# Four reorderings in a six-layer transformer kernel: normalisation, expert sum, value tiles, rotary attention

## The diff under test

At the start of the grouped-query stage the rows are normalised ahead of the first angle step, and the second step comes after the copy of the transposed rows. The experts' sum becomes a tree of four additions in place of one reduction, the first of them after four relus. One value tile moves from the trials to the key units, and the other tiles' places in both move with it, as does ScalarE's copying. In the rotary stage the sums of probabilities stand ahead of the next tile's rotation, the weighed values' bias ahead of the head normalisation, the output projection ahead of the head transposes, and the next-but-one tile's preparation behind the finished rows.

```diff
--- before.py
+++ after.py
@@ -1025,8 +1025,8 @@
     HEADS_PER_STAGE = 4
     STAGES = H // HEADS_PER_STAGE
     LAG = 2 * KV
-    VALUES_BY_UNIT = {2: 0, 5: 1, 9: 2, 15: 3}
-    VALUES_BY_TRIAL = {1: 4, 5: 5, 9: 6, 13: 7, 17: 8, 21: 9, 25: 10, 27: LONE}
+    VALUES_BY_UNIT = {2: 0, 5: 1, 9: 2, 13: 3, 15: 4}
+    VALUES_BY_TRIAL = {2: 5, 7: 6, 12: 7, 17: 8, 21: 9, 25: 10, 27: LONE}
     VALUES_LAST = (LONE + 1, LONE + 2)
     STEPS = PAIRS * len(COLS)
     WINDOW = CUTS[1]
@@ -1477,14 +1477,15 @@
                             low_copy(u - 10)
                         if u == 13:
                             power(2)
+                        if u == 15:
+                            copy_values(3)
                         if u >= 14:
                             low_copy(KV + u - 14)
-                    copy_values(3)
                     power(3)
+                    copy_values(4)
                     low_copy(6)
                     low_copy(7)
                     table_sin(b + 1, True)
-                    copy_values(4)
                     low_copy(8)
                     table_turns(b + 1)
                     copy_values(5)
@@ -1742,15 +1743,15 @@
                     v.wait_ge(stats_done.sem, stats_done.at(0, t + 1))
                     v.sem_inc(paused.sem, 1)
                     v.bn_aggr(ln_mean_var[:, t, :], ln_stats[:, t, :]).then_inc(mean_var_done.sem, 1)
-                v.wait_ge(inv_freq_loaded.sem, inv_freq_loaded.at(0))
-                angle_step(0, 1)
                 v.wait_ge(ln_rstd_done.sem, ln_rstd_done.at(0))
                 for t in range(TILES):
                     v.tensor_scalar(xn_all[:, t, :], x_all[:, t, :], ln_mean_var[:, t, 0:1], ln_rstd[:, t:t + 1],
                                     ALU.subtract, ALU.mult).then_inc(xn_done.sem, 1)
-                angle_step(0, 2)
+                v.wait_ge(inv_freq_loaded.sem, inv_freq_loaded.at(0))
+                angle_step(0, 1)
                 v.wait_ge(turned.sem, turned.at(0, TILES))
                 v.tensor_copy(xnT_all[:, 0, :], pv_ps[:, 0, :]).then_inc(xnT_done[0].sem, 1)
+                angle_step(0, 2)
 
                 def move_head(head):
                     v.wait_ge(head_done.sem, head_done.at(0, head + 1))
@@ -2673,11 +2674,12 @@
                     soft.exponentials(a, t)
                     if t + 1 < TILES:
                         copy_values(t + 1)
+                        soft.copy_turned(a, t)
                         head_power(t + 1)
                     else:
                         experts.exponential(a, 0)
                         experts.power(a, 1)
-                    soft.copy_turned(a, t)
+                        soft.copy_turned(a, t)
                     if t + 2 < TILES:
                         powers(t + 2)
                     elif t + 1 < TILES:
@@ -2783,12 +2785,12 @@
                     soft.tensor(pe, t, K.ident)
                     weigh(t)
                     if t + 1 < TILES:
+                        project_out(t)
                         turn_heads(t + 1)
+                        scores(t + 1)
                     else:
                         experts.turn(pe, 1)
-                    project_out(t)
-                    if t + 1 < TILES:
-                        scores(t + 1)
+                        project_out(t)
                 pe.wait_ge(rows_done.sem, rows_done.at(TILES - 1))
                 for t in range(TILES):
                     experts.tensor(pe, t)
@@ -2903,27 +2905,29 @@
                 for t in range(TILES):
                     soft.peaks(v, t)
                     if t + 1 < TILES:
+                        soft.sums(v, t)
                         rope(t + 1)
+                        add_bias(t)
+                        normalise_heads(t + 1)
+                        if t + 2 < TILES:
+                            N.statistics(v, t + 2)
+                        else:
+                            experts.statistics(v, 0)
+                        copy_heads(t + 1)
+                        finish(t)
+                        if t + 2 < TILES:
+                            prepare(t + 2)
+                        else:
+                            experts.normalise(v, 0)
                     else:
                         experts.copy_turned(v, 0)
                         experts.statistics(v, 1)
-                    soft.sums(v, t)
-                    if t + 1 < TILES:
-                        normalise_heads(t + 1)
-                        copy_heads(t + 1)
-                    else:
+                        soft.sums(v, t)
                         experts.choose(v, 0)
                         experts.normalise(v, 1)
-                    add_bias(t)
-                    if t + 2 < TILES:
-                        N.statistics(v, t + 2)
-                        prepare(t + 2)
-                    elif t + 1 < TILES:
-                        experts.statistics(v, 0)
-                        experts.normalise(v, 0)
-                    else:
+                        add_bias(t)
                         experts.copy_turned(v, 1)
-                    finish(t)
+                        finish(t)
                 experts.hide(v, 0)
                 for t in range(TILES):
                     experts.vector(v, t)
@@ -3031,6 +3035,8 @@
         self.weight_done = S.sig("weight_done")
         self.expert_done = S.sig("expert_done", per=4)
         self.relu_done = S.sig("relu_done", per=8)
+        self.half_done = S.sig("half_done", per=2)
+        self.pair_done = S.sig("pair_done")
         self.mixed_done = S.sig("mixed_done")
         self.y_done = S.sig("y_done")
 
@@ -3099,8 +3105,14 @@
     def mix(self, v, t):
         if t > 0:
             v.wait_ge(self.y_done.sem, self.y_done.at(t - 1))
-        v.wait_ge(self.relu_done.sem, self.relu_done.at(t, 8))
-        v.tensor_reduce(self.mixed[:, :], self.act_out.rearrange("p e d -> p d e"), AX.X, ALU.add).then_inc(self.mixed_done.sem, 1)
+        for first in (0, 4):
+            v.wait_ge(self.relu_done.sem, self.relu_done.at(t, first + 4))
+            v.tensor_tensor(self.act_out[:, first:first + 2, :], self.act_out[:, first:first + 2, :],
+                            self.act_out[:, first + 2:first + 4, :], ALU.add).then_inc(self.half_done.sem, 1)
+        v.wait_ge(self.half_done.sem, self.half_done.at(t, 2))
+        v.tensor_tensor(self.act_out[:, 0:2, :], self.act_out[:, 0:2, :], self.act_out[:, 4:6, :], ALU.add).then_inc(self.pair_done.sem, 1)
+        v.wait_ge(self.pair_done.sem, self.pair_done.at(t))
+        v.tensor_tensor(self.mixed[:, :], self.act_out[:, 0, :], self.act_out[:, 1, :], ALU.add).then_inc(self.mixed_done.sem, 1)
         v.wait_ge(self.mixed_done.sem, self.mixed_done.at(t))
         if t > 1:
             v.wait_ge(self.stored[t % 2].sem, self.stored[t % 2].at(t // 2 - 1))
```

## The computation

```python
x = x + _L0_xattn_ref(...)   # attention over a context of 1601 tokens
x = x + _L0_attn_ref(...)    # gated attention
x = x + _L0_ffn_ref(...)     # top 2 of 8 relu experts       <- touched
x = x + _L1_xattn_ref(...)   # grouped-query attention        <- touched
x = x + _L1_attn_ref(...)    # rotary attention               <- touched
x = x + _L1_ffn_ref(...)     # top 2 of 8 gelu experts

# _L0_ffn_ref
gate_logits = jnp.einsum('nsd,de->nse', x, gate_w) + gate_b
_, top_idx = jax.lax.top_k(gate_logits, K)
all_out = jax.nn.relu(jnp.einsum('nsd,edo->nseo', x, expert_w) + expert_b)
sel = jnp.take_along_axis(all_out, top_idx[..., None], axis=2)
return sel.mean(axis=2)

# _L1_xattn_ref: 16 heads of 128, 4 key/value heads, 1601 + 64 keys
q = _rope(_rms_norm(draft_hidden @ Wq.T), draft_position_ids)
k = _rope(_rms_norm(kv_in @ Wk.T), full_position_ids)
v = kv_in @ Wv.T
attn = softmax(q @ k.T * SCALE) @ v
return attn @ Wo.T

# _L1_attn_ref: 16 heads of 16
q = _layernorm(_rotary((_layernorm(x, qn_g, qn_b) @ Wq + bq) * scale, x), ln_g, ln_b)
k = _layernorm(_rotary((_layernorm(x, kvn_g, kvn_b) @ Wk + bk) * scale, x), ln_g, ln_b)
w = softmax(causal(q @ k.T / sqrt(hd)))
return (w @ v) @ Wo + bo
```

## Where the time went without the edit

| | before |
|---|---|
| median of 3 runs | 1970.34 us |
| lowest, highest | 1962.18, 1974.92 us |
| the profiled execution, its own time | 1970.93 us |
| its span | 1969.2 us |
| its granted TensorE clock, mean | 0.943 |
| TensorE matmuls busy | 1690.6 us (86%) |
| TensorE weight loads busy | 1109.0 us (56%) |
| VectorE busy | 1275.6 us (65%) |
| ScalarE busy | 906.6 us (46%) |
| GpSimd busy | 565.5 us (29%) |

### Profiler output for the unedited kernel

How to read it: one execution, slowest core, us unless ns; L and a number is a source line. 1 busy time by engine, 2 the same in 40 slices (tenths; PEclk the granted TensorE clock), 3 DMA queues, 4 the chain that set the end, 5 groups by cost and what they waited for, 6 DMA issues and landing times. The chain is left out here.

```text
span 1969.2 us, 37427 instructions
## 1 busy us (share of the span) xinstructions
PE 1690.6 (86%) x13588; PEld 1109.0 (56%) x13588; DVE 1275.6 (65%) x2465; ACT 906.6 (46%) x1509; POOL 565.5 (29%) x564
## 2 busy tenths in 40 slices
PE   5789788788966887678999999999999999997566
PEld 2455455555543566333765748476674848566444
DVE  6575376357525775458777686877768687765674
ACT  6356545645633442235436363644636364462223
POOL 5133033213303333007043151604215160420110
PEclk9999899999977998888999999999999999999678
DMA  3765584387454002143112021211212120110100
GB/s 125 188 159 141 115 206 127 95 191 169 107 132 144 10 9 110 58 144 99 46 55 70 31 70 45 90 45 55 69 33 70 43 90 35 55 35 25 52 16 25
DMA packets 100888, 166.44 MB, mean 85 GB/s; under 512 B 16521, under 2 KB 91175, under 8 KB 100010
## 3 DMA queue, kind: packets, MB, share of 16 engines
q1 hardware_dynamic: 67402, 112.07, 17.3%
q10 hardware_dynamic: 33376, 52.79, 12.1%
HBM read 137.07 MB, written 27.77 MB: 84 GB/s over the span
## 5 line engine op out<-in xcount | busy, mean ns | idle before, releaser
L1856 DVE TENSOR_TENSOR gqa_work<-gqa_big_ps,gqa_work 128x512 f32<-128x512 f32 x208 | 140.8, 690 | 121.1 <-PE gqa_big_ps L1648 103.9
L1668 PEld LDWEIGHTS gqa_pv_ps<-gqa_v,gqa_work 128*128 128x128 f32 x1664 | 199.7, 191 | 7.4 <-ACT gqa_work L1511 3.3
L1547 PE MATMUL gqa_big_ps<-gqa_weights_ctxT,gated_weights_wqk 128*128 128x416 f32 (+1 forms) x524 | 199.9, 522 | 4.5 <-DVE gqa_by_sin L1804 4.5
L1668 PE MATMUL gqa_pv_ps<-gqa_v,gqa_work 128*128 128x129 f32 x1664 | 202.2, 275 | 0.0
L1648 PE MATMUL gqa_big_ps<-gqa_q,gqa_k 128*128 128x256 f32 x832 | 198.0, 381 | 1.2 <-DVE gqa_peaks L1832 1.2
L1511 ACT ACTIVATE gqa_work<-gqa_work 128x1024 f32<-128x1024 f32 x104 | 109.9, 1057 | 174.0 <-DVE gqa_work L1856 174.0
L1606 PE MATMUL gqa_pv_ps<-gated_weights_wv,gqa_weights_ctxT 128*128 128x512 f32 x384 | 186.5, 609 | 3.0 <-ACT gqa_v L1442 3.0
L1804 DVE SCALAR_TENSOR_TENSOR gqa_by_sin<-gqa_big_ps,gqa_norm_w,gqa_sin 64x416 f32<-64x416 f32 (+1 forms) x260 | 169.1, 650 | 6.2 <-POOL gqa_k L1340 0.2
L1340 POOL TENSOR_TENSOR gqa_k<-gqa_k,gqa_by_sin 128x416 f32<-128x416 f32 (+1 forms) x128 | 127.2, 994 | 152.6 <-DVE gqa_by_sin L1804 149.8
L1648 PEld LDWEIGHTS gqa_big_ps<-gqa_q,gqa_k 128*128 128x128 f32 x832 | 151.9, 190 | 31.2 <-issue 11.5
L1832 DVE TENSOR_REDUCE gqa_peaks<-gqa_big_ps 128x1 f32<-128x416 f32 (+1 forms) x256 | 133.7, 583 | 41.9 <-PE gqa_big_ps L1628 41.9
(11 more groups left out here) (439 smaller groups left out, 3199.5 us busy)
## 6 DMA issues: line engine op xcount, KB each, us to landing
cross_k_stack<-cross_k_spread ACTq DMA_DIRECT2D x32, 672.0 KB, 13.4
gqa_work<-gqa_rstd_rows SPq DMA_DIRECT2D x24, 832.0 KB, 4.9
cross_k_stack<-cross_k_spread ACTq DMA_DIRECT2D x32, 528.8 KB, 9.6
gqa_weights_ctxT<-in_ctxT SPq DMA_DIRECT2D x7, 1601.0 KB, 6.5
cross_k_spread<-cross_k_parts SPq DMA_DIRECT2D x24, 448.0 KB, 6.3
cross_k_spread<-cross_k_parts SPq DMA_DIRECT2D x24, 352.5 KB, 2.9
gqa_pos<-in_pos SPq DMA_DIRECT2D x10, 800.5 KB, 4.2
gqa_work<-gqa_rstd_rows SPq DMA_DIRECT2D x8, 834.0 KB, 4.2
```

The costliest lines, as they stand in the source:

```text
L1547: mm = pe.matmul(big_ps[:, u % 3, 0:hi - lo], wk[:, m, g * D:(g + 1) * D], ctxT[:, m, lo:hi], start=(m == 0), stop=(m == CH - 1))
L1668: mm = pe.matmul(pv_ps[:, i // 3, i % 3 * 129:i % 3 * 129 + 129], prob[0:n, j % SLOTS, i, :], v_sb[0:n, PLACE[j], i // 2, :], start=(j == ...
L1856: v.tensor_tensor(prob[0:n, j % SLOTS, 4 * half:4 * half + 4, :].rearrange("p i k -> p (i k)"), big_ps[0:n, 2 * (j % 2) + half, :], peak_r ...
```

## Forecast, written ahead of the run

No single limit: chains of short steps in which one engine waits for the next. Gains of 5.4 + 2 + 4 + 9 = 20 us, cut to 18 for GpSimd overlap and clock changes, gave 1952 us, range 1942 to 1965.

## Measured

The kernel now needs 1.4% less time.

The changed kernel took 1943.21 us (median of 4, 1942.59 to 1944.41) against 1972.24 us of the kernel before (median of 4, 1962.18 to 1974.92, the three shown ahead and one more beside the changed kernel). The ratio is 0.986, with a 95% interval of 0.984 to 0.9879. The profiled execution has a span of 1941.0 us, 28.2 us under the 1969.2 us of before.

A forecast was written before the change was run, and what follows sets the result against it.

The forecast's parts named there:

- 2 us for the transposes: Rotary stage: head transposes no longer wait behind the weighing, taking some 2 us off a 2.81 us wait.
- All four terms: Forecast gains: experts 5.4 us, start of the context (grouped-query) stage 2, value tiles 4, rotary stage 9.
- The sums ahead of the rotation: Rotary stage, VectorE: the sums of probabilities (1.6 us) slip into the 2.73 us wait for the projection.
- The third turn: Rotary stage: gain 2 us, against 3.5 in the others; where the projection comes early, sums wait for the second exponential.
- The output projection: Rotary stage, TensorE: now ahead of the head transposes, the output projection gives back near 1 us.
- The microseconds subtracted for GpSimd and the clock: Whole kernel: 20 us of gains cut to 18 us for GpSimd overlapping VectorE elsewhere and clock changes.
- Experts: Relu experts: three adds (1.85 us) replace a 3.65 us reduction; 1.8 us in three tiles, third hidden by TensorE; gain 5.4 us.
- Start of the grouped-query stage: Context stage start: normalising before the angles, in VectorE's 3.97 us frequency wait, brings transposes and first head 2 us earlier.
- Value tiles: Eight batches: a 1.9 us tile fills TensorE's 2.13 us idle; ScalarE's copies limit gain to 0.5 us each, 4 us.
- The feared way to the other side: Batches: fourth unit group's square sums, behind another value tile, delay roots, key products and VectorE some 4 us each; 1982 us.

## Review

### Why the forecast had the direction right and the size too small

The change took the kernel from 1972.2 to 1943.2 us, a ratio of 0.986; the forecast was 1952 us, 18 us less, and held a change of under 1% to be a little likelier than a larger gain. The main cause of the outcome is the new order of the rotary stage, where the stretch from the first tile's peaks to the last tile's value bias went from 88.3 to 72.8 us, 15.5 of the 28.2 us by which the profiled spans differ. With the rotary order alone put back, 13.3 us of that returned. The forecast gave it 9 us. Its sum doesn't follow from its own terms either: for a full turn (from one tile's peaks to the next's) it named 1.6 us for the sums, 2 us for the transposes and 1 us given back, which make 2.6 us, and put 3.5. All four terms came out above their forecast (7.1, 3.1, 5.0 and 15.5 us for 5.4, 2, 4 and 9), and the forecast's range, with its lower end at 1942 us, holds the measured time by 1.2 us, which is in part luck.

**What the turns lost.** The three turns shrank by 4.2, 5.9 and 5.1 us, where 3.5, 3.5 and 2 were forecast. On VectorE, behind the start of the rotation, each lost the sums (1.6 us) and 1.0 us of two multiplies that GpSimd no longer slows; the wait for the transposed heads went from 2.3, 2.8 and 2.5 us to 1.2, 0.1 and 0.1 us. In the third turn VectorE's waits for the output projection and the scores also went from 2.1 to 0.6 us, and 2.1 us were handed back, as the rotation started later.

**Which engine's order it was.** With the whole old order the three turns took 74.5 us; with the sums of probabilities moved ahead of the rotation, 68.3 us; with VectorE and ScalarE in their new order and TensorE in its old one, 67.2 us; with TensorE's too, 61.4 us. So the sums' place and TensorE's order carry most of it, about 6 us each. Each figure is from one execution, and with the same rotary code the three turns took 59.9 and 61.4 us in two others, so the 1.0 us of the middle step isn't clear of that. ScalarE's earlier copy was not moved alone: TensorE's new order may need it.

**The sums ahead of the rotation.** The forecast was that they fit into VectorE's 2.73 us wait for the projection. In the first two turns they do: the rotation starts 5.7 us after the peaks in the traces of before and after alike. But that wait isn't always there. With the rotary order put back the rotation started 5.6, 3.7 and 3.7 us after the peaks, the latter two behind projections of 1.10 and 1.03 us on TensorE, where before they took 1.81 and 1.92 us at a lower granted clock. That the sums cost nothing there rested on the clock of the execution that the forecast was read from. With the sums alone moved (all else in the old order) the three turns shrank from 74.5 to 68.3 us, 2.1 us a turn, where the work that left the path was 1.6 us; the multiplies of the heads took 0.69 us each there too.

**The third turn.** The forecast said that where the projection comes early, the sums wait for the second exponential, and put 2 us on this turn. The wait came as said, and the rotation started 5.7 us after the peaks in place of 3.6. But the turn still went from 23.78 to 18.72 us, as everything behind the rotation was 7.2 us shorter. This term was mis-sized by 3 us.

**The output projection: the step that failed.** The forecast held that the projection, now ahead of the head transposes, gives back near 1 us a turn. It did so in the first turn, where it took 3.45 us at a granted clock of 0.56 and VectorE waited 1.2 us for the heads. Over the three turns its new place gains. With TensorE alone back in its old order the three periods took 67.2 us against 61.4 us, so the new place is worth 5.9 us, 2 us a turn. Ahead of the transposes it runs in time in which TensorE would wait for VectorE anyway; in two of the three turns it took 1.99 us and TensorE then waited 0.20 us more for the heads, so it delayed nothing. Behind them it stood between the copy of the heads and both the scores and the finished rows, and VectorE waited 1.86 us for it. It also ran behind 4.44 us of idle TensorE and the 1.1 us of transposes, at a granted clock of 0.51 (the 1.2 GHz level), and took 3.62 us against 1.99 us at full clock. I had charged the projection to the queue in which it stands, and not asked which engine was late at that point.

**The microseconds subtracted for GpSimd and the clock.** The forecast took 2 us off for GpSimd overlapping VectorE elsewhere and for clock changes. The traces show the reverse. In the old order GpSimd's division ran beside VectorE's two multiplies of the heads, which took 0.96 and 1.41 us; in the new order they take 0.69 us each, and what now runs beside the divisions (the second sum, small scalings, an addition that reads PSUM) isn't slowed: that addition takes 0.69 us in both. GpSimd lost time as well: its second division took 1.49 us in the old order and 1.04 us in the new. With the division cut to an eighth, in the old order, the multiplies took 0.64 and 0.69 us, which shows the overlap as the cause. The turns took 75.0 us there against 74.5 us: VectorE waited the saved microsecond out before the copy of the heads, and what TensorE gained by the earlier division (the stretch from the rotation to that copy was 0.7 to 1.2 us shorter a turn) was lost to slower projections ahead of the third rotation. In the new order the wait before the copy is 0.1 us in two of the three turns, so the 1.0 us may count there; that part wasn't measured by itself. The clock of the projections ahead of the rotation, too, is told from these traces and has no experiment of its own. The Trainium skill, "SBUF — State Buffer", section "Who interferes with whom", says that a VectorE instruction with two SBUF inputs contends with a GpSimd instruction that reads SBUF, while one with at most one SBUF input, outside the two-port modes, does not. By that rule the two multiplies (both inputs in SBUF) slow down and the addition from PSUM doesn't; the traces agree, with 0.96 and 1.41 against 0.69 us.

**Experts: right mechanism, a term left out.** Three adds of 0.69, 0.69 and 0.43 us stand behind the last relu, 1.9 us with gaps, where a reduction of 3.65 us stood; in the first, second and last tiles that makes the 5.4 us forecast, and the third tile's sum is hidden, as said: TensorE works without a break from that tile's transposes to the last products (812.4 to 827.0 us before). Measured were 7.1 us. The rest, 1.6 us, is TensorE's clock in the third tile: 2.6 us from the copied rows to the logits at a granted clock of 1.00, and 4.2 us before at 0.64. With the single reduction put back, the stretch took 46.17 us again against 39.19 us and the clock was down to 0.64 in the same place (3.9 us from the copied rows to the logits). TensorE stands idle 2.9 us ahead of both the second and the third tile in the two kernels with the reduction, and 1.1 us in the changed one, so the lower level comes with the longer pauses; it fell behind the second of them.

**Start of the grouped-query stage.** Forecast 2 us, measured 3.1 us between the two traces, and 2.0 to 4.0 us over the seven that have the new order. The rows are normalised 6.3 us after the stage's start in place of 9.5 us, and the wait for the frequencies fell from 3.97 to 0.81 us. It wasn't run by itself.

**Value tiles: right, and the traces show the reason given.** TensorE's 2.13 us of idle time ahead of the trials took the tile, but the gain was 0.6 us a batch and 5.0 us in all (forecast 0.5 and 4). In the middle of the trials TensorE now waits 1.37 us for a copy that stands behind table work in ScalarE's queue. With the tiles' places put back the batches took 5.4 us more. The feared way to the other side, later roots delaying the key products, cost nothing that shows: ScalarE began the roots 0.3 us ahead of the trials in place of 1.4 us, and GpSimd's waits for the spread roots grew from 7.9 to 12.9 us over the 8 batches, but no batch became longer for it (113.85 us each).

**What no edit explains.** The stages ahead of all edits, the same code in every kernel, took 773 to 788 us in eight profiles; why stays open. A whole time carries that with it: the kernel with the value tiles put back had the lowest median, 1938.9 us, though its edited stretch was 5.4 us longer. The stage by stage account stands on stretches that repeat within 0.1 us where they don't depend on TensorE's clock, and within about 2 us where they do.

### What to carry to other kernels

Work of a queue that can be done while another engine is late belongs ahead of the instruction that waits for that engine. To price such a move, ask what TensorE would be doing at that moment, and not how long the moved work is: the same projection was free ahead of a wait in two of three turns, and cost 2 us a turn behind it. An early result helps only as far as the next engine's queue lets it through: with the sums moved alone, TensorE still idled 5.7 us for a copy that stood behind another activation. Where a kernel's untouched stages vary by 15 us between executions, effects of 5 us are measured by the length of the edited stretch in the trace.

### What the runs showed of the hardware that was not expected

- An instruction of GpSimd beside them lengthened VectorE's multiplies with both inputs in SBUF from 0.69 to 0.96 and 1.41 us, 1.0 us in all, and GpSimd's second division from 1.04 to 1.49 us. In the old order VectorE waited the microsecond out later on.
- Pauses of TensorE have a second price. Behind 4.44 us of idle time and four transposes an eight-instruction projection took 3.62 us at a granted clock of 0.51, and it took 1.99 us at 1.00; and a VectorE reduction longer by 1.8 us brought 1.3 and 1.6 us more of TensorE time in the third expert tile, in both kernels that have the reduction (a stretch of 46.2 and 46.3 us) and in none of the six with the adds (39.2 us each).
- A sum over eight strided parts (128x256 out of 128x2048, fp32) took 3.65 us as one reduction, and 3 x 0.69 + 0.43 = 2.5 us as four adds, of which only 1.9 us, with gaps, lie behind the last part.
